# A decoder kernel: the high butterfly factors as block matrices on TensorE with moves inside the chip, and products of a zero tile near the end

**Trace summary.** One profiled execution on the slowest core, in us unless ns is written; L12 is line 12 of the kernel. 1 busy time (PEld: TensorE's weight loads), 2 busy tenths in 40 slices (PEclk: granted clock), 3 DMA queues, 4 the chain that ended last, 5 costly groups with the idle time before them and its releaser, 6 DMA issues.

```text
span 220.1 us, 3802 instructions; the slowest of 8 cores (214.8 to 220.1 us)
## 1 busy us (share of the span) xinstructions
PE 191.0 (87%) x1406; PEld 118.6 (54%) x1406; DVE 140.7 (64%) x279; ACT 96.1 (44%) x205; POOL 100.6 (46%) x69
## 2 busy tenths in 40 slices
PE   7969999999980799999999999877999998763975
PEld 2644754645540665477976876345455655432552
DVE  4223486697999954378368969897350267999400
ACT  4322504157440426797628545240548785311010
POOL 3200599999999700023948917382620000077000
PEclk9979999999997589999999999999999999995555
DMA  6999999300000000000000000000000000000000
GB/s 142 287 332 339 308 348 349 126 3 1 0 3 0 0 0 3 0 3 0 3 0 1 4 0 1 0 3 0 3 0 0 3 3 0 0 0 1 3 21 21
DMA packets 2258, 12.73 MB, mean 58 GB/s; under 512 B 256, under 2 KB 832, under 8 KB 1600
## 3 DMA queue, kind: packets, MB, share of 16 engines
q1 hardware_dynamic: 2096, 12.21, 17.3%
q10 hardware_dynamic: 144, 0.27, 0.3%
HBM read 12.25 MB, written 0.23 MB: 57 GB/s over the span
## 4 chain that ended last, share of the span: by engine, by line
PE 65%; DVE 24%; ACT 6%; issue 4%; ACTq 0%; DVEq 0%
DVE pk_up L1347 7%; PE PS L308 6%; PE PS L299 5%; PE PS L653 5%; PE PS L588 5%; PE PS L382 5%; PE PS L406 3%; PE PS L490 3%; PE PS L502 3%; PE PS L282 2%; DVE negmax L1304 2%; ACT PT L940 2%; PE PS L430 2%; PE PS L443 2%; PE PS L458 2%
## 5 line engine op out<-in xcount | busy, mean ns | idle before, releaser
L940 ACT ACTIVATE PT<-PS 125x896 f32<-125x896 f32 (+1 forms) x32 | 28.6, 913 | 15.7 <-PE PS L406 8.0
L1304 DVE TENSOR_REDUCE negmax<-PS 112x2 f32<-112x224 f32 (+1 forms) x32 | 19.1, 659 | 5.3 <-PE PS L382 5.3
L1683 POOL TENSOR_TENSOR pk_xown<-pk_xown 128x704 f32<-128x704 f32 x6 | 10.2, 1692 | 21.8 <-DVE pk_xown L1436 21.8
L264 POOL TENSOR_TENSOR K<-K,V 112x352 f32<-112x352 f32 x3 | 2.7, 889 | 33.7 <-DVE V L1408 33.7
L1347 DVE SCALAR_TENSOR_TENSOR pk_up<-f_g,pk_up 128x257 f32<-128x257 f32 x16 | 16.7, 1106 | 1.1 <-ACT pk_up L966 1.1
L430 PE MATMUL PS<-PT,V 125*32 125x112 f32 (+1 forms) x512 | 16.2, 266 | 1.1 <-ACT PT L940 1.0
L430 PEld LDWEIGHTS PS<-PT,V 125*32 125x32 f32 (+1 forms) x512 | 12.1, 111 | 7.7 <-issue 4.6
L1233 DVE TENSOR_TENSOR X<-PS,X 112x256 f32<-112x256 f32 x8 | 3.4, 424 | 19.3 <-PE PS L653 11.3
L382 PE MATMUL PS<-K,Q 64*112 64x487 f32 x64 | 15.4, 587 | 0.0
L406 PE MATMUL PS<-Q,K 64*125 64x448 f32 (+1 forms) x64 | 14.9, 536 | 0.0
L653 PE MATMUL PS<-pk_down,d_lowA 128*112 128x256 f32 (+1 forms) x24 | 11.7, 657 | 2.2 <-ACT d_lowA L1056 1.3
(11 more groups left out here) (207 smaller groups left out, 451.2 us busy)
## 6 DMA issues: line engine op xcount, KB each, us to landing
pk_fp<-fp SPq DMA_DIRECT2D x1, 2112.0 KB, 33.2
pk_up<-up SPq DMA_DIRECT2D x1, 2084.0 KB, 19.6
pk_down<-down SPq DMA_DIRECT2D x1, 2072.0 KB, 24.0
pk_xown<-xown SPq DMA_DIRECT2D x1, 1282.0 KB, 13.9
pk_rope<-rope SPq DMA_DIRECT2D x1, 1024.0 KB, 27.8
pk_cross<-cross SPq DMA_DIRECT2D x1, 768.0 KB, 25.8
pk_ctx<-ctx SPq DMA_DIRECT2D x1, 750.0 KB, 8.4
pk_xaux<-xaux SPq DMA_DIRECT2D x1, 649.0 KB, 10.2
```

Of the source, the lines that this page charges most:

```text
L940: act.activation(PT[0:n, slot], PS[0:n, bk.at(name):bk.at(name) + NS, 0:R * T], ACT.Exp).then_inc(*bk.read(name))
L1304: last = v.tensor_reduce(negmax[:, b, :, at], PS[0:T, bank:bank + NS, lo:hi], AX.X, ALU.max, negate=True)
L1683: gp.tensor_tensor(xr, xr, magic, ALU.add).then_inc(s("m_rounded"), 1)
```

**Timings so far.**

- time, median of 3 runs (221.44 to 221.93): 221.48 us
- the profiled execution's own time: 221.94 us
- its span on the slowest core (core 1): 220.1 us
- spans of the 8 cores: 214.8, 220.1, 219.4, 214.8, 216.0, 215.9, 215.3, 215.2 us
- PE busy: 191.0 us (87%), 1406 instructions
- DVE, ACT, POOL busy: 140.7, 96.1, 100.6 us
- chain that ended last, by engine: PE 65%, DVE 24%, ACT 6%

**Reference program.**

```python
def butterfly(y, weights, dim):          # weights (10, 512, 2, 2), dim = 1024
    lead = y.shape[:-1]
    for stage in range(weights.shape[0]):
        s = 2 ** stage
        nb = dim // (2 * s)
        yr = y.reshape(*lead, nb, 2, s)
        a, b = yr[..., 0, :], yr[..., 1, :]
        w = weights[stage].reshape(nb, s, 2, 2)
        na = w[..., 0, 0] * a + w[..., 0, 1] * b
        nb2 = w[..., 1, 0] * a + w[..., 1, 1] * b
        y = jnp.stack([na, nb2], axis=-2).reshape(*lead, dim)
    return y
h = jnp.einsum('bsd,dh->bsh', x, W_exp) + b_exp
h = butterfly(h, up_weights, D_HIDDEN)
h = jax.nn.gelu(h + up_bias, approximate=False)
h = butterfly(h, down_weights, D_HIDDEN)
y = jnp.einsum('bsh,hd->bsd', h, W_con) + b_con
return y + down_bias
...
x = x + attn(layernorm(x))       # causal attention, one head
x = x + xattn(layernorm(x), ctx) # self and context attention, 16 heads, gated
x = x + ffn(layernorm(x))        # above
x = x + attn(layernorm(x))       # rotary, 16 heads ("r")
x = x + xattn(layernorm(x), ctx) # rms norm of queries and keys ("c")
x = x + ffn(layernorm(x))        # weights and tokens rounded to FP4 in blocks of 16 ("m")
```

**Modification.** The three high stages are now a block matrix for each tile (16 groups of 8x8, spread over 128x128). POOL multiplies the coefficients and fills the blocks, PE applies them, and 8 transfers inside the chip put rows of one tile beside those of the others, once for the up weights and twice for the down weights (there and back). ACT and DVE no longer do stages of the up weights, POOL none of the down weights, and the four calls of PE that turned the up weights are gone. 42 products of a zero tile are put between the last calls of PE. The order of calls is another one on each engine; the diff of the orders is cut to parts of PE's.

```diff
-    "up": (("f_low", NLOW + 24), ("f_wexp", NHT * (D + 1)), ("f_high", 2 * HIGH * NHT), ("f_upb", NHT)),
-    "down": (("d_low", NLOW + 16), ("d_wcon", NHT * D), ("d_high", 2 * HIGH * NHT)),
+    "up": (("f_low", NLOW + 24), ("f_wexp", NHT * (D + 1)), ("f_high", HIGH * NHT * NHT), ("f_upb", NHT), ("same", 16)),
+    "down": (("d_low", NLOW + 16), ("d_wcon", NHT * D), ("d_high", HIGH * NHT * NHT)),
...
             def spin(times, n, bank):
 
                 pe.wait_ge(s("zeros"), 1)
+                for wait in bk.idle(bank):
+                    pe.wait_ge(*wait)
                 for _ in range(times):
                     pe.matmul(PS[:, bank, 0:n], zeros[:, 0:128], zeros[:, 0:n], start=True, stop=True)
...
-            def turn_up(k, half, bank):
-                pe.wait_ge(s("f_op2"), 2 * HIGH)
+            def unfold_up(k, half, bank):
+                pe.wait_ge(s("f_block"), 3)
+                pe.wait_ge(s("f_moved"), 16 * NHT)
                 take(f"f_up{k}{half}", bank)
                 for i in range(4):
-                    last = pe.transpose(PS[:, bank, i * 128:(i + 1) * 128], f_wexp[:, 4 * half + i, k * 128:(k + 1) * 128], ident)
+                    t = 4 * half + i
+                    last = pe.matmul(PS[:, bank, i * 128:(i + 1) * 128], f_wexp[:, t, k * 128:(k + 1) * 128], f_block[:, t * 128:(t + 1) * 128],
+                                     start=True, stop=True)
                 last.then_inc(*bk.full(f"f_up{k}{half}"))
...
+            def unfold_down(j, bank):
+                pe.wait_ge(s("d_block"), 3)
+                take(f"d_h{j}", bank)
+                for i in range(2):
+                    t = 2 * j + i
+                    last = pe.matmul(PS[:, bank, i * D:(i + 1) * D], d_block[:, t * 128:(t + 1) * 128], d_wcon[:, t, :], start=True, stop=True)
+                last.then_inc(*bk.full(f"d_h{j}"))
+
             def fold_down(j, bank):
-                pe.wait_ge(s("d_folded"), 4 * HIGH)
+                pe.wait_ge(s("d_moved"), 16 * NHT)
+                pe.wait_ge(s("d_low"), LOW - 1)
                 take(f"f_down{j}", bank)
                 for i in range(2):
-                    last = pe.matmul(PS[:, bank, i * D:(i + 1) * D], d_lowM[:, 2 * j + i, :], d_w1[:, 2 * j + i, :], start=True, stop=True)
+                    last = pe.matmul(PS[:, bank, i * D:(i + 1) * D], d_lowM[:, 2 * j + i, :], d_wcon[:, 2 * j + i, :], start=True, stop=True)
...
+            spin(3, 512, 0)
+            turn_sums("c", 1, 2)
+            m_turn(0, 3)
+            m_product(0, 0, 6)
+            m_product(0, 1, 2)
+            spin(4, 512, 0)
+            m_turn(1, 4)
+            m_product(1, 1, 4)
             m_product(1, 0, 2)
-            m_product(1, 1, 6)
-            m_turn_hidden(0, 1, 6)
-            m_turn_hidden(0, 0, 7)
-            m_down(0, 0, 7)
+            spin(28, 512, 0)
+            m_turn_hidden(0, 0, 4)
+            m_turn_hidden(0, 1, 5)
+            m_down(0, 0, 4)
             m_down(0, 1, 0)
-            m_turn_hidden(1, 0, 6)
-            m_down(1, 0, 6)
+            spin(4, 512, 0)
+            m_turn_hidden(1, 0, 5)
+            m_down(1, 0, 5)
             m_turn_hidden(1, 1, 2)
+            spin(3, 512, 0)
             m_down(1, 1, 0)
...
-            def fold_up(j, lot):
-
-                old, new = (f_g0, f_wexp) if j % 2 == 0 else (f_wexp, f_g0)
-                v.wait_ge(s("f_op1"), 2 * j + lot + 1)
-                for t in range(4 * lot, 4 * lot + 4):
-                    last = v.scalar_tensor_tensor(out=new[:, t, :], in0=old[:, t, :], scalar=f_highc[:, j, t, 0:1], in1=f_part[:, t, :],
-                                                  op0=ALU.mult, op1=ALU.add)
-                last.then_inc(s("f_op2"), 1)
...
+            def high_blocks(name, high, block, part):
+
+                sem = s(f"{name}_block")
+                if part == 0:
...
+                    gp.tensor_tensor(high[:, 0], high[:, 0], high[:, 1], ALU.mult).then_inc(sem, 1)
+                    gp.wait_ge(sem, 1)
+                    gp.tensor_tensor(high[:, 0], high[:, 0], high[:, 2], ALU.mult).then_inc(sem, 1)
                 else:
-                    gp.wait_ge(s("d_folded"), 4 * j + 3)
-                    gp.tensor_tensor(new[:], new[:], d_part, ALU.add).then_inc(s("d_folded"), 1)
+                    gp.wait_ge(sem, 2)
+                    gp.tensor_tensor(block.rearrange("p (n l) -> p n l", l=16), bcast(high[:, 0], 2, 16), bcast(col["same"], 1, NHT * NHT),
+                                     ALU.mult).then_inc(sem, 1)
...
+            def move_down(name, sem):
+
+                for j in range(4):
+                    sp.wait_ge(*bk.done(f"{name}{j}"))
+                for t in range(NHT):
+                    if name == "d_h":
+                        sp.dma_start(d_wcon[:, t, :], d_part[16 * t:16 * t + 16]).then_inc(s(sem), 16)
+                    else:
+                        sp.dma_start(d_wcon[16 * t:16 * t + 16], d_part[:, t, :]).then_inc(s(sem), 16)
...
+            move_down("d_h", "d_moved")
+            move_up()
+            move_down("f_down", "d_back")
```

More of the change, by code:

```diff
@@ L100, in emptied, with idle @@
         return [self.done(other) for other in before]
+    def idle(self, bank):
+        return [self.done(self.last[bank])] if bank in self.last else []
     def full(self, name):
@@ L459, in output, with fold_up @@
                 last.then_inc(*bk.full(f"{st}_o{b}"))
-            def fold_up(t, bank):
+            def fold_up(j, bank):
                 pe.wait_ge(s("f_low"), LOW - 1)
                 pe.wait_ge(s("ld_up"), 16)
-                take(f"f_g{t}", bank)
-                pe.matmul(PS[:, bank, 0:D + 1], f_lowM[:, t, :], f_wexp[:, t, :], start=True, stop=True).then_inc(*bk.full(f"f_g{t}"))
-            def turn_up(k, half, bank):
-                pe.wait_ge(s("f_op2"), 2 * HIGH)
+                take(f"f_g{j}", bank, 2)
+                for i in range(2):
+                    last = pe.matmul(PS[:, bank + i, 0:D + 1], f_lowM[:, 2 * j + i, :], f_wexp[:, 2 * j + i, :], start=True, stop=True)
+                last.then_inc(*bk.full(f"f_g{j}"))
@@ L473, in turn_up, with unfold_bias @@
                 last.then_inc(*bk.full(f"f_up{k}{half}"))
+            def unfold_bias(bank):
+                pe.wait_ge(s("f_block"), 3)
+                pe.wait_ge(s("f_moved"), 16 * NHT)
+                take("f_hb", bank)
+                for t in range(NHT):
+                    last = pe.matmul(PS[:, bank, t:t + 1], f_block[:, t * 128:(t + 1) * 128], f_wexp[:, t, D:D + 1], start=True, stop=True)
+                last.then_inc(*bk.full("f_hb"))
+            def unfold_down(j, bank):
+                pe.wait_ge(s("d_block"), 3)
+                take(f"d_h{j}", bank)
+                for i in range(2):
+                    t = 2 * j + i
+                    last = pe.matmul(PS[:, bank, i * D:(i + 1) * D], d_block[:, t * 128:(t + 1) * 128], d_wcon[:, t, :], start=True, stop=True)
+                last.then_inc(*bk.full(f"d_h{j}"))
@@ L494, in f_contract @@
             def f_contract(b, half, bank):
-                for j in (2 * half, 2 * half + 1):
-                    pe.wait_ge(*bk.done(f"f_down{j}"))
+                pe.wait_ge(s("d_back"), 16 * NHT)
                 pe.wait_ge(*bk.done(f"f_h{b}{half}"))
@@ L501, in f_contract @@
                 for t in range(4 * half, 4 * half + 4):
-                    last = pe.matmul(PS[0:T, bank, 0:D], hT[b][:, t, :], f_down[:, t, :], start=t == 0, stop=t == NHT - 1)
+                    last = pe.matmul(PS[0:T, bank, 0:D], hT[b][:, t, :], d_wcon[:, t, :], start=t == 0, stop=t == NHT - 1)
                 if half == 1:
@@ L671, in tensor @@
[L671 to L674, removed]
+            context_values("x", x_wva, 0, 1, 2)
+            context_values("x", x_wva, 0, 0, 1)
+            a_turn(1, 0)
+            context_values("x", x_wva, 1, 1, 2)
+            a_weighted(1, 3)
+            a_weighted(0, 0)
+            context_keys("x", x_wka, 1, 0, 1)
+            a_output(0, 0)
+            context_keys("x", x_wka, 0, 0, 3)
@@ L685, in tensor @@
+            turn_tokens("x", 1, 1, 2)
+            x_project(0, "q", 1)
+            x_values(1, 0)
+            x_project(1, "k", 2)
+            x_project(0, "k", 1)
+            x_values(0, 0)
+            x_scores(0, 0, 3, 2)
             x_scores(0, 0, 1, 0)
-            x_scores(0, 1, 0, 4)
+            x_scores(0, 0, 0, 4)
             x_scores(0, 0, 2, 2)
[L688 to L692, removed]
@@ new lines, in tensor @@
+            context_keys("x", x_wka, 0, 1, 7)
+            fold_up(2, 4)
+            x_scores(0, 1, 3, 6)
+            x_scores(0, 1, 1, 2)
+            fold_up(0, 4)
+            unfold_down(1, 6)
+            unfold_down(0, 7)
+            unfold_down(3, 2)
+            x_scores(0, 1, 2, 4)
+            fold_up(1, 0)
+            unfold_down(2, 2)
+            fold_up(3, 4)
+            x_project(1, "q", 7)
+            x_scores(0, 1, 0, 2)
+            fold_down(3, 6)
```

(254 more changed lines are left out.)

449 lines of the change are left out of this document (128 added, 321 removed).

**Outcome.** The edit cost 0.54% of the run time.

The changed kernel takes 222.89 us, median of 9 runs (222.2 to 224.0). Against the kernel before on the same chip the ratio is 1.0054, 95% interval 1.0029 to 1.0078: half a per cent slower, where 5% faster was forecast. (The median of all runs of before in this comparison, 231.6 us, holds disturbed runs; the ratio leaves them out.)

The account below looks back on a forecast made before the run. TensorE was taken to bound the kernel nearly everywhere. 221.5 - 9 - 6 + 2.6 + 1.7 + 1.5 = 212.3 us, less 2.5 for better order: 209.8; predicted 209.5 us, between 204 and 214.5.

Parts of the forecast that it names:

- better order: Over the whole kernel: the freed VectorE lets later work stand in better order, 2.5 us back, an estimate.
- those zero products: Near the end, before the hidden values: 28 lose 1.6 us (6.2 us in a 4.6 us wait), the other 14 about 1 us.
- the new products of the down weights: On TensorE: 8 added products of 216 ns each, 1.7 us lost.
- I allow 1.5 us for TensorE waiting on the transfers inside the chip: TensorE waiting for data moved between partitions inside the chip: 1.5 us lost, an allowance.
- VectorE's relief: Between 55 and 75 us: high stages leave VectorE, nearly all of TensorE's 7.0 us wait back, and about 2 us more.
- The zero products should keep most of that away: Near the end: zero products avoid most of some 6 us of slow clock (0.50), 6 us back on the slowest core.
- The other side that the forecast named: Zero products fail to hold the clock, adding 8 us; down-weight products stall on transfers, eating 7.0 us: 223 us; slower 0.04.

**Why the prediction was wrong.**

The forecast was 209.5 us (204 to 214.5), from 221.5: about 9 us back because TensorE would no longer stand behind row maxima queued after VectorE's stages of the up weights, 6 us back because products of a zero tile would keep the clock up near the end, 2.5 us by better order, and against it 2.6 us for those zero products, 1.7 us for the new products of the down weights and 1.5 us for waits on the transfers inside the chip.

**The main cause, and the step that failed: "I allow 1.5 us for TensorE waiting on the transfers inside the chip".** It cost 14.4 us on the slowest core. TensorE stood 8.0 us at the first product that needs moved down weights and 3.4 us at the first that needs moved up weights, and took 3.0 us more for the products around them, because its granted clock fell from 1.00 to 0.50 (from the higher of its two levels, 2.4 GHz, to the lower, 1.2 GHz) while it stood. The clock read 0.50 up to 66 us and 1.00 only from 68 us, although TensorE had steady work from 63.4 us on. With these sixteen transfers and the two waits for them left out, and all else kept, the kernel took 208.59 us, 0.9405 of the kernel before, and between 45 and 90 us TensorE waited nowhere for more than 0.2 us. The forecast with 14.4 in place of 1.5 is 222.4 us; 222.89 us was measured. That the two are so near is in part luck, as the end of the kernel gave back 1.6 us more than was forecast (below).

Why the term was mis-sized: the forecast gives it without counting bytes. The two sets are sixteen transfers of 128 KB, 2.1 MB in all. The same cores loaded their inputs at some 290 to 350 GB/s, at which 2.1 MB take 6 to 7 us; inside the chip it was slower, 148 GB/s over the 14 us from 50 to 64 us. TensorE came to the first product that needs moved weights 1.5 us after the issuing had begun, and the next 16 products in its order needed moved weights too. Where TensorE had other ready work the moving cost nothing: during the last eight transfers, between 90 and 102 us, it was busy for all of the 12 us.

It is not the issuing. Eight transfers one after another on one queue took 6.4 us to issue, and that looks like the cause; but with the up weights' eight on a second queue the two waits became one of 14.7 us, of which 7.5 us lay behind the last issue, and the kernel took 224.64 us, no gain.

It is not the clock in the main. With 48 products of a zero tile put into the waits, the up products ran at full speed on seven of eight cores, yet TensorE still stood for the transfers when the zero products were done, and the kernel took 221.9 us. The stretch around the waits became 1.9 us shorter, a small part of the 14.4 us.

**VectorE's relief: borne out as a sum.** The 7.0 us wait for row maxima is gone, and in the kernel without the first sixteen transfers the cores reach the last attention's final turn of sums (which stands just before the FP4 layer) at 172.7 us (median) in place of 182.4 us: 9.7 us earlier. The forecast's terms for this part are 9 and 2.5 us back and 1.7 us lost, 9.8 us. How the 9.7 us divide between VectorE's relief and the new order is not shown, as no run changed one without the other.

**The tail, a second step that failed: "The zero products should keep most of that away".** The size was near, the reason was not. From that turn to the end the slowest core takes 32.0 us in place of 37.0 us, so 5.0 us came back where 6 less 2.6 was forecast. But the changed kernel without its 42 zero products took 222.88 us, with them 222.89 us, and from that turn to the end its eight cores needed 31.3 to 32.3 us without the zero products and 31.9 to 32.0 us with them. So the 5.0 us did not come from the zero products. They delayed the hidden values' turn by 1.3 us and gave 1.3 us back at the clock; 28 of them took 6.2 us, as forecast, in a wait of 4.6 us.

Put into the kernel before, such zero products do help: 218.26 us, 0.9833 of before. The gain lies on its two slowest cores, whose clock had been 0.50 and 0.51 to the end (37.0 and 36.6 us from that turn on); all eight then took 32.6 to 32.7 us, where the other six had taken 33.0 to 33.3 us. How much a tail can give back thus depends on the run of the kernel before that one compares with: in five of the 35 runs of it taken beside the experiments no core had a mean granted clock under 0.94, and these took 219.1 to 222.0 us; in all others at least one core was at 0.93 or less, and they took 221.7 us or more.

**The other side that the forecast named.** It put 223 us on the case that the transfers stall TensorE and that the zero products take 442 ns each. The number is almost the measured one, but only the first half happened, with 11.4 us of waits in place of the 7.0 us it named; the zero products took 222 ns each. That the number fits is luck.

**What stays open.** In the kernel before, the clock of two cores was at 0.50 and 0.51 from 201 us to the end of the kernel; in the changed kernel without zero products the second group of products near the end was at full speed again on all eight cores of the profiled execution (1.09 us for 4). The order of the two turns of hidden values differs between them, and no run tells whether that is the reason. Nor was an order found that hides the first sixteen transfers: with the products that need them moved back behind ten other calls of the attention, the kernel took 220.02 us (0.9885 of before), with no wait for a transfer but 7.7 us of waits for VectorE and ScalarE in their place. Why the moves inside the chip were slower than the load is open too. They differ from it in two ways at least: in packets of about 1 KB (2304 for 2.1 MB, where the load moved 4.6 MB in 336 packets) and in having 16 partitions at one end and 128 at the other. No run changed either.

**What to carry to other kernels.**

A stage that goes from a slower engine to TensorE can need its data in other partitions, and then the price is the move: count its bytes and divide by a rate before calling it small, and take the rate from a transfer of the same shape: the rate of the load would have given 6 to 7 us here, where the moving took about 14 us. Look in the consumer's order for where the moved data is first needed, and count the ready work between that place and the start of the transfers; calls that wait for another engine are not ready work. An idle stretch costs TensorE twice, once by the wait and once by the clock after it, but filling it with empty products gives back the second part alone, and only as long as they end before the real work is ready.

**What the runs showed of the hardware that was not expected.**

- Transfers between partitions inside the chip moved 141 GB/s with the transfer engines 100% busy (two queues, 50 to 65 us), and 171 to 202 GB/s at 86% to 101% (one queue, 54 to 62 us); the input load moved 328 GB/s in 13 to 27 us of the kernel before, and up to 356 GB/s in a slice of the changed kernel. The Trainium skill, "DMA: Bandwidth & Descriptors", section "Where 436 GB/s comes from", gives 435 GB/s as the bound for transfers within SBUF, the memory on the chip. These transfers, with 16 partitions at one end and 128 rows of 1 KB at the other, stay under half of that bound, so it is no estimate of their rate.
- A second issuing queue made each transfer about twice as long (6.4 and 7.1 us from issue to landing for 3.6 and 3.2 us) and the whole no shorter: the waits of 8.0 and 3.4 us became one of 14.7 us.
- After the same kind of wait of 4.6 us, the clock stayed at 0.50 and 0.51 for the 19 us to the end on two cores of the kernel before, and came back within the tail on the other six, at 0.82 to 0.85 in the mean.
